# Products that nobody reads, issued on TensorE around the node stages of a graph network

**Trace summary.** The page is one execution under the profiler, slowest core; times in us unless marked ns, Lnnn a source line. Parts: engine busy times, 40 slices in busy tenths (PEclk is TensorE's granted clock), DMA queues, the critical chain, the costliest instruction groups (busy, mean ns, idle before and its releaser), DMA issues.

```text
span 4661.3 us, 76465 instructions
## 1 busy us (share of the span) xinstructions
PE 3264.3 (70%) x29394; PEld 2723.7 (58%) x29394; DVE 2331.4 (50%) x6836; ACT 1671.9 (36%) x2722; POOL 2163.2 (46%) x2136
## 2 busy tenths in 40 slices
PE   6888558886767775488775577775577773577772
PEld 5777447775456664276663466663466563466652
DVE  5766445543236555355554355564344453344454
ACT  5655110000345553365551455543122232032222
POOL 5755335653434453534443554542544443444442
PEclk8988668887778897688887788886687785788885
DMA  4544225542135443244442354441333331333331
GB/s 133 174 152 145 105 83 185 185 149 82 60 113 164 154 161 106 72 160 156 154 155 63 100 162 157 159 144 31 88 109 99 113 102 37 92 107 104 113 97 28
DMA packets 315270, 553.74 MB, mean 119 GB/s; under 512 B 112467, under 2 KB 148829, under 8 KB 314828
## 3 DMA queue, kind: packets, MB, share of 16 engines
q1 hardware_dynamic: 239304, 468.97, 30.0%
q0 software_dynamic: 68000, 68.64, 6.7%
q10 hardware_dynamic: 7780, 14.10, 0.8%
HBM read 383.47 MB, written 168.03 MB: 118 GB/s over the span
## 4 chain that ended last, share of the span: by engine, by line
PE 61%; issue 22%; DVE 11%; another core or an unknown queue 4%; ACT 1%; DMA 1%; POOL 0%; DVEq 0%; SPq 0%; POOLq 0%; ACTq 0%
PE ps L1609 56%; PE ps L1569 2%; DVE ringG L1089 2%; DVE edge_side L1089 2%; DVE big L1058 1%; DVE ringG L1142 1%; PE ps L1578 1%; PE ps L1630 1%; DVE ringG L1136 0%; POOL nodes L705 0%; PE ps L1661 0%; DVE ringG L1082 0%; ACT ringG L845 0%; DVE ringG L1199 0%
## 5 line engine op out<-in xcount | busy, mean ns | idle before, releaser
L1609 PE MATMUL ps<-big 128*128 128x192 bf16 (+1 forms) x25662 | 2804.5, 262 | 819.8 <-issue 812.2
L1609 PEld LDWEIGHTS ps<-big 128*128 128x128 fp8e4 (+1 forms) x25662 | 2333.0, 103 | 1181.5 <-issue 1102.1
L705 POOL DMA_INDIRECT ringG<-tab,src_i x1560 | 1547.4, 992 | 1715.5 <-DVE ringG L1089 719.6
L1058 DVE TENSOR_SCALAR big<-src_hot,node_f 128x1536 bf16<-128x1536 int16 (+1 forms) x897 | 579.3, 670 | 934.1 <-PE ps L1609 535.2
L790 ACT COPY big<-ps 128x384 f32<-128x384 f32 (+1 forms) x468 | 207.6, 483 | 1202.4 <-PE ps L1609 1003.6
L1089 DVE SCALAR_TENSOR_TENSOR ringG<-ringG,same 128x64 f32<-128x64 f32 x2075 | 585.0, 282 | 65.7 <-ACT ringG L834 23.3
L819 ACT ACTIVATE big<-src_hot,node_minus 128x1536 bf16<-128x1536 int16 (+1 forms) x273 | 417.0, 1563 | 322.4 <-remote 172.3
L825 ACT ACTIVATE big<-big,ones 128x1536 bf16<-128x1536 bf16 (+1 forms) x273 | 417.0, 1563 | 2.1
L705 POOL DMA_INDIRECT ringG<-in_x,src_i x260 | 300.8, 1157 | 191.8 <-DVE ringG L1089 112.6
L1199 DVE SCALAR_TENSOR_TENSOR ringG<-ringG,expo 128x65 f32<-128x65 f32 x830 | 238.1, 287 | 276.5 <-ACT ringG L845 198.9
L1142 DVE TENSOR_TENSOR ringG<-ringG,edge_side 128x512 f32<-128x512 f32 x156 | 108.1, 693 | 517.0 <-PE ps L1609 252.1
(11 more groups left out here) (264 smaller groups left out, 1865.9 us busy)
## 6 DMA issues: line engine op xcount, KB each, us to landing
big<-kept SPq DMA_DIRECT2D x234, 576.0 KB
sums<-ringG SPq DMA_DIRECT2D x260, 256.0 KB
big<-kept SPq DMA_DIRECT2D x78, 768.0 KB
edge_side<-q_at_start SPq DMA_DIRECT2D x156, 256.0 KB
src_hot<-hot_src SPq DMA_DIRECT2D x91, 384.0 KB
sums_w<-ringG SPq DMA_DIRECT2D x104, 264.0 KB
ringG<-tab,src_i POOLq DMA_INDIRECT x1560
edge_side<-ef_mix SPq DMA_DIRECT2D x156, 160.0 KB
```

The lines of the kernel that those rows point to most:

```text
L705: return pool.indirect_dma_start(out=out_ap, out_offset=None, in_=table, in_offset=bass.IndirectOffsetOnAxis(ap=index, axis=0))
L1058: ins = v.tensor_scalar(HOTS[t][r], src_hot[m % 2][r], node_f[r, t:t + 1], None, ALU.is_equal, **narrow(t))
L1609: mm = pe.matmul(ps[:, b, 0:256 + n] if wide else ps[:, b, to:to + n], HOTS[t][:, u * P:(u + 1) * P], opener[:, 0:256 + n] if wide else sp ...
```

**Old kernel.**

| what | us |
|---|---|
| median of 3 runs | 4622.16 |
| lowest, highest | 4613.23, 4636.94 |
| profiled execution | 4663.09 |
| its span | 4661.3 |
| TensorE busy | 3264.3 (70%) |
| VectorE, ScalarE, GpSimd busy | 2331.4, 1671.9, 2163.2 |
| granted TensorE clock, mean | 0.797 |

**Reference program.**

```python
def _L0_gnn_ref(...):            # x[src] summed at dst, two dense layers, batch norm
    agg = jax.ops.segment_sum(x[src], dst, num_segments=N_NODES)
    h = jax.nn.relu((x + agg) @ W1 + b1) @ W2 + b2
    ...
def _L1_gnn_ref(...):            # the same sum, three dense layers (64, 256, 256, 64)
    ...
def _L2_gnn_ref(...):            # three layers: messages per edge, sum at dst, GRU cell
    for l in range(N_LAYERS):
        cat = jnp.concatenate([h[src], h[dst], edge_features], axis=-1)
        m = jax.nn.relu(cat @ msg_W1[l] + msg_b1[l]) @ msg_W2[l] + msg_b2[l]
        agg = jax.ops.segment_sum(m, dst, num_segments=n_nodes)
        h = _gru_cell(agg, h, ...)
    ...
def _L3_gnn_ref(...):            # two attention layers
    ...
x = _layernorm(x + _L0_gnn_ref(x, ...)); x = _layernorm(x + _L1_gnn_ref(x, ...))
x = _layernorm(x + _L2_gnn_ref(x, ...)); x = _layernorm(x + _L3_gnn_ref(x, ...))
```

**Change tried.** TensorE gets products of a weight tile with itself (128 x 192, bf16), written to a PSUM bank that nobody reads then. `to_wave` issues 280, 500 and three times 260 of them after the last evictions of passes 0 to 4. In the first two node stages 110 more stand behind the first carries, and in the first stage six stand ahead of each later step's product (20 ahead of the first product of its second part). 30 or more are issued as a loop of ten. A new semaphore lets TensorE wait until VectorE has read bank 7, which it does behind the last edge sum of pass 0.

```diff
@@ -389,7 +389,7 @@
         tail_gap, tail_scale, tails_ready = sem("tail_gap"), sem("tail_scale"), sem("tails_ready")
         bn_scale_ready, bn_done = sem("bn_scale_ready"), sem("bn_done")
         spread_ready, spread_done = sem("spread_ready"), sem("spread_done")
-        prep_filled, prep_drained = sem("prep_filled"), sem("prep_drained")
+        prep_filled, prep_drained, prep_read = sem("prep_filled"), sem("prep_drained"), sem("prep_read")
         deg_ready, carried, node_weighted, normed = sem("deg_ready"), sem("carried"), sem("node_weighted"), sem("normed")
         out_done = sem("out_done")
         OPEN = 8
@@ -1367,7 +1367,9 @@
                 return v.bn_stats(bn_chunk[:, c, :], FM[2][0:D, c * CH:min(N, (c + 1) * CH)])
 
             v.wait_ge(prep_drained, 4)
-            link(v.tensor_tensor(b_pq[:, 0, :], b_pq[:, 0, :], ps[:, 7, 3 * D + P:3 * D + 2 * P], ALU.add))
+            v.tensor_tensor(b_pq[:, 0, :], b_pq[:, 0, :], ps[:, 7, 3 * D + P:3 * D + 2 * P], ALU.add
+                            ).then_inc(prep_read, 1)
+            v.wait_ge(prep_read, 1)
             run_wave("gin0", {"l0_carry": node_sums("l0_carry", 0, add_x), "l0_stats": chunk_stats})
             link(v.bn_aggr(bn[:, 0:2], bn_chunk[:].rearrange("p c s -> p (c s)")))
             v.sem_inc(bn_scale_ready, 1)
@@ -1511,14 +1513,36 @@
         def _(pe):
             pe.wait_ge(consts_made, 7)
 
-            def run_wave(phase, work):
-                names = [name for name, _ in PHASES[phase]]
+            def run_wave(phase, work, before=None, between=0):
+                names, first = [name for name, _ in PHASES[phase]], True
                 for name, c in wave(phase):
                     if is_filled(name):
                         k = names.index(name)
+                        if k and (between or before):
+                            idle_products(7, before if first and before else between)
+                            first = False
                         if k:
                             pe.wait_ge(*done(names[k - 1], c))
                         work[name](c).then_inc(filled, 1)
+
+            def idle_products(bank, number):
+
+                def ten():
+                    for _x in range(10):
+                        pe.matmul(ps[:, bank, 0:NLAYER * D], w_e_parts[:, 0, 0:P], w_e_parts[:, 0, :], start=True,
+                                  stop=True)
+                if number < 30:
+                    for _x in range(number):
+                        pe.matmul(ps[:, bank, 0:NLAYER * D], w_e_parts[:, 0, 0:P], w_e_parts[:, 0, :], start=True,
+                                  stop=True)
+                else:
+                    with pe.Fori(0, number // 10) as _:
+                        ten()
+
+            def to_wave(k, number):
+
+                pe.wait_ge(evicted, OPEN + BANKS_BEFORE[k + 1])
+                idle_products(5, number)
 
             def carries(tails, width=D):
 
@@ -1687,16 +1711,20 @@
                           start=True, stop=True)
             pe.matmul(ps[:, 7, at + P:at + 2 * P], enc_wide[D:P, :], w_pq[D:P, 0, :], start=True, stop=True
                       ).then_inc(prep_filled, 1)
+            pe.wait_ge(w_e_split, 1)
+            pe.wait_ge(prep_read, 1)
+            to_wave(0, 280)
             pe.wait_ge(summed, NG)
-            run_wave("gin0", {"l0_carry": carries(last_row_of(0)), "l0_T": turn(yN),
+            run_wave("gin0", before=110, between=6, work={"l0_carry": carries(last_row_of(0)), "l0_T": turn(yN),
                               "l0_w1": product([(w01[:], FM[0][0:D])]), "l0_w2": product([(w02[:], FM[1][0:D])])})
-            run_wave("gin0_end", {"l0_back": node_product(FM[1][0:D], centre[:], D)})
+            run_wave("gin0_end", before=20, between=6, work={"l0_back": node_product(FM[1][0:D], centre[:], D)})
             pe.wait_ge(split_ready, 2)
             fetch_unit(1, trip_of(0), True)
             with pe.Fori(1, TRIPS) as i:
                 fetch_unit(1, trip_of(i))
+            to_wave(1, 500)
             pe.wait_ge(summed, 2 * NG)
-            run_wave("gin1", {
+            run_wave("gin1", before=110, work={
                 "l1_carry": carries(last_row_of(1)), "l1_T": turn(yN),
                 "l1_w1a": product([(w11[:, 0:P], FM[0][0:D])], P), "l1_w1b": product([(w11[:, P:HID], FM[0][0:D])], P),
                 "l1_w2a": product([(w12[:, 0, 0:P], FM[1]), (w12[:, 1, 0:P], FM[2])], P),
@@ -1711,6 +1739,7 @@
                 if l == 0:
                     pe.wait_ge(w_e_in, 16 * len(COMBOS))
                 message_pass(l)
+                to_wave(2 + l, 260)
                 pe.wait_ge(summed, (3 + l) * NG)
                 pe.wait_ge(deg_ready, l + 1)
                 work = {f"T{l}": gathered_turned(l), f"agg{l}": product([(w_m2[:, l, :], FM[0][0:W])]),
```

**Forecast.** The prediction took the work left in the second stage to be bound by TensorE, the passes untouched. Its terms, 10 - 9 + 5, gave plus 6 us on 4622: 4628 us, within 4590 to 4668.

**Effect.** The kernel now needs 2.6% more time.

The changed kernel took 4734.24 us (median of 10 runs, 4711.57 to 4767.08), the kernel before 4620.37 us beside it (10 runs, 4590.56 to 4636.94). The ratio is 1.0257, with a 95% interval of 1.0224 to 1.0289: 2.6% slower, 114 us.

A forecast was written before the change was run, and what follows sets the result against it.

The forecast's parts named there:

- each product 82 ns: Products added ahead of the node stages: one takes 7.83 / 95, 82 ns at full clock; 500 take 41 us, 280 need 25.
- The first stage, forecast plus 5 us: Node stage after the first pass: later first turn, mostly given back by doubled clock, less six products a step: plus 5 us.
- The forecast delay: First stage: 280 products, the carries and 110 more move the first turn from 539.96 to about 564 us.
- The return: First stage: doubling the clock of a wave at 0.50 gives back perhaps 18 of these 24 us.
- The second stage, forecast plus 8 to 12 us: After the second pass: first turn near 1179 us, not 1150.98; of these 28 us at most 24 were busy at half clock.
- The message stages, forecast minus 2 to 4 us each: Three message stages: added products hide and first turns shrink from 1.94 to 1.07 us at full clock; 9 us in all.
- 260 products hide behind the wait for the sums: Message stages: sums arrive 23.55 us after the last edge products; 260 products take 21 to 24 us, so they hide.
- Forecast was plus 6 us: Whole kernel: 10 for the second stage, minus 9 for the message stages, plus 5 for the first, on 4622 us.
- a loop whose turn-around isn't free: Loops of ten products: costly turns would make the kernel slower, no size given; slower by over 0.5% had chance 0.28.

**Why the prediction was wrong.**

**The main cause, and the step that failed.** The prediction gave each product 82 ns and let the loops run at that rate from the pass' end: 280 in 25 us, 500 in 41. They do so only while GpSimd is quiet: the stages came out 104 us longer, mainly because products that were to hide in idle time stood in a stall. GpSimd's 25 gathers of the node sums take 31 us at the start of every such stage, and TensorE, once 54 to 72 products (74 and 79 of the wide ones) have passed from their start on, gets one product in 0.7 to 2.8 us, seldom two or three, until some 4 us past their end. In the changed kernel that cost 30 us in the first stage (529.4 to 559.4) and 30 in the second, and 178 and 215 products were still to run behind it, 17 and 20 us. With the gathers held back until the products were through, the loop of 500 took 41.41 us; with the products made wide, 38% as many, the stall began 16.2 us after the first gather and not 5.4.

**The first stage, forecast plus 5 us, was plus 35.6.** The forecast said that the first turn moves back by 24 us and that the full clock returns 18. The turn moved by 54 (78.6 us after the pass' end, from 24.8), and 18 came back (83.2 to 64.9 us from the first turn to the next pass). The forecast delay was short by the stall. The return was right in size by luck, and wrong in cause: with the products ahead of the stages alone the steps ran at 0.56 and 16 us came back all the same (66.8 us). The steps of the kernel before had 24.9 us of waits in them, for node sums above all; these steps, begun later, had 2.1. The products between the steps held the clock at 1.00 (586 to 620 us) and were 176 in number, some 14 us at 82 ns: clock and products together won 2 us (66.8 to 64.9). The forecast's own sum doesn't come out either: 24 less 18 is 6 before the six products a step are added, and it put 5.

**The second stage, forecast plus 8 to 12 us, was plus 35.5.** The turn moved by 57 us (80.6, from 23.2) and not 28. The return was 22 us, where 16 to 20 had been forecast.

**The message stages, forecast minus 2 to 4 us each, were plus 12.4, 10.2 and 10.4.** That 260 products hide behind the wait for the sums would have held without the stall: with the gathers held back they took 23 to 24 us. As it was the last 12, 18 and 26 of them stood in it, and the stage's first product came 3, 8 and 15 us later. In the first of the three, where only 3 us were lost so, the rest was lost behind: of the products that still pass once the gathers run, the added ones had taken most. Before, three chunks' first products got through and the stall behind them was 12.9 us; after, one chunk's, and the idle time was 20.0 us. With 150 products that end before the gathers, the message stages lasted 111.8, 112.6 and 139.9 us, as before.

**The sum.** Forecast was plus 6 us; the stages give plus 104 us, the medians plus 114. The prediction named a loop whose turn-around isn't free as the way to slower. That wasn't it: the turns cost nothing (82.8 ns a product over 50 turns). The rows to see it were in the profile before: 12.9 us of "issue" ahead of one product of the message stage, and 812 us of "issue" ahead of the one-hot products of the edge passes, gaps that lie almost all behind the start of a run of indirect DMAs. The prediction does not mention them.

**What the full clock is worth here.** It was there as meant: the second stage ran 65 us at 1.00 (1227 to 1292 us). But the kernel before had reached 0.94 by itself in that stage from 1181 us on, 30 us behind its first turn, and what it ran at half clock until then was 21.4 us of work that stood under gathers of 31 us. With the products inside the first two stages alone the first turns came some 29 us late and the kernel's ratio was 1.0028 (0.9997 to 1.0059); with 150 products ahead of four stages, clear of the gathers, the clock had fallen again when the first turn came (8.90 idle us) and nothing was won. The Trainium skill, page "TensorE: Matmul & The Clock Gate", section "Part 1: The HAM clock gate (the "warmup" mystery)", says that the throttled state is the default and activity lifts it; the trace agrees, with 0.50 in the second stage of the kernel before (1150 to 1160 us) and 1.00 behind the products.

**What to carry to other kernels.**

Products that nobody reads are not free where TensorE is idle: they take instructions, and while GpSimd issues a long run of indirect DMAs the next instructions are what TensorE lacks. Before filling an idle stretch, look at what GpSimd does in it, and look at gaps of "issue" that no semaphore explains: they are the place where added instructions wait. Here 150 products that ended before the gathers cost nothing that could be measured, and the same columns in 38% of the instructions cost 1.0% where the narrow ones cost 2.6; the two were not tried together. A full clock that lapses before the first real product was worth nothing.

**What the runs showed of the hardware.**

- A run of GpSimd's indirect DMAs, 1.25 us apart, holds TensorE back with no semaphore behind it. The onset goes more nearly by the number of products than by time or columns (54 to 79 in all cases seen, 5 to 8 us with narrow and 16 to 17 us with wide ones), its end lies 4.3 to 4.5 us behind the last DMA where narrow products wait; inside it most products start at multiples of about 0.70 us from one another. That what runs short is instructions, and not something else of which each product takes one, is inferred from this count. The medians follow the stages of the profiled runs within 10 to 30 us (+114 and +104 in the changed kernel, +76 and +92 without the products inside the stages, +62 and +91 with the gathers held back).
- It holds for a loop of ten products too, whose body is small. The Trainium skill, page "Runtime: NRT & Kernel Launch", section "Instruction fetch mechanics", says that a taken branch forces a fetch only where its target isn't in the window of instructions that the engine holds; the loop's turns at 82.8 ns a product, with the gathers held back, agree. In the stall of the second stage (1168 to 1198 us) the queues that load instructions carried no packet. Which part it is then, the sequencer or the path to the engine, no run here shows, nor whether it is GpSimd's issuing that does it or the transfers that it starts.
- Identical products with the same weights start 82 to 83 ns apart for 192 columns at full clock, in a loop of ten as well as unrolled, and 216 ns apart for 512 columns, in a loop of ten.
- A busy TensorE can be granted 0.50: in the first stage with the products ahead of it alone, it was busy 20.46 of 22 us (590 to 612) with float32 products, and the clock was 0.50 throughout. In the changed kernel, with six bf16 products ahead of each such step, it was 1.00 (586 to 620).
